# Flamingo-style gated cross-attention with an int8 feed-forward: the setup of K, V and the weights rearranged around the first chunk

**Profiler page.** The page is one execution under the profiler, slowest core; times in us unless marked ns, Lnnn a source line. Parts: engine busy times, 40 slices in busy tenths (PEclk is TensorE's granted clock), DMA queues, the critical chain, the costliest instruction groups (busy, mean ns, idle before and its releaser), DMA issues. The chain is left out here.

```text
span 1275.5 us, 18412 instructions
## 1 busy us (share of the span) xinstructions
PE 1139.5 (89%) x6227; PEld 707.5 (55%) x6274; DVE 899.8 (71%) x1305; ACT 708.2 (56%) x1134; POOL 648.4 (51%) x434
## 2 busy tenths in 40 slices
PE   5675999999999999999999757999999999798887
PEld 4354677777677777777777533434444444343333
DVE  3544677777777777777777646989899898555554
ACT  3454577777777677776766332454333333544442
POOL 4255777977788777887779520000000000266666
PEclk9787899999999999999999978999999999899999
DMA  7328356655655556555545335889666763699995
GB/s 251 160 19 225 72 143 163 145 142 143 156 136 141 155 152 153 124 135 134 126 105 96 84 120 175 275 246 264 238 222 234 242 217 138 229 370 364 346 361 213
DMA packets 269763, 236.47 MB, mean 185 GB/s; under 512 B 236031, under 2 KB 236543, under 8 KB 259072
## 3 DMA queue, kind: packets, MB, share of 16 engines
q1 hardware_dynamic: 269264, 231.84, 61.2%
q10 hardware_dynamic: 432, 3.78, 0.9%
HBM read 96.39 MB, written 83.49 MB: 141 GB/s over the span
## 5 line engine op out<-in xcount | busy, mean ns | idle before, releaser
L791 PE MATMUL work<-xqT,W_T 128*128 128x512 bf16 x992 | 231.7, 381 | 22.7 <-DMA xqT<-xq 15.0
L791 PEld LDWEIGHTS work<-xqT,W_T 128*128 128x128 bf16 x1024 | 96.9, 98 | 151.4 <-DVE hs L1408 24.4
L820 PE MATMUL work<-Wd_T,hq 128*128 128x512 bf16 x689 | 157.3, 384 | 16.5 <-DVE hq L1464 15.5
L539 POOL TENSOR_TENSOR Pl<-Pr,Ph 128x1232 f16<-128x1232 f32 x64 | 156.6, 2447 | 25.5 <-ACT Ph L923 25.5
L575 POOL PARTITION_ALL_REDUCE gmr<-gm x1 | 0.4, 354 | 329.5 <-DVE gm L1442 329.5
L1073 ACT ACTIVATE sil<-work,wsc 128x512 f32<-128x512 f32 x128 | 87.7, 686 | 124.4 <-PE work L791 111.5
L532 POOL TENSOR_TENSOR Pr<-Pr,r 128x1232 f32<-128x1232 f32 x64 | 144.1, 2252 | 5.0
L581 POOL TENSOR_TENSOR y<-y,x 128x1024 f32<-128x1024 f32 x32 | 111.4, 3481 | 68.1 <-DVE y L1470 68.1
L525 POOL TENSOR_TENSOR fd<-Pr 128x624 f32<-128x624 f32 x60 | 92.1, 1536 | 71.3 <-ACT Pr L915 71.3
L820 PEld LDWEIGHTS work<-Wd_T,hq 128*128 128x128 bf16 x704 | 67.8, 99 | 107.1 <-issue 30.7
L923 ACT ACTIVATE Ph<-Pr 128x1232 f16<-128x1232 f32 x64 | 78.8, 1232 | 83.3 <-POOL Pr L532 70.2
(11 more groups left out here) (164 smaller groups left out, 2457.4 us busy)
## 6 DMA issues: line engine op xcount, KB each, us to landing
hl<-h_dram SPq DMA_DIRECT2D x30, 1408.0 KB, 9.0
h_dram<-hs SPq DMA_DIRECT2D x60, 512.0 KB, 3.4
xs<-in_x SPq DMA_DIRECT2D x16, 1024.0 KB, 5.1
x_dram<-xs SPq DMA_DIRECT2D x16, 1024.0 KB, 5.0
x<-x_dram SPq DMA_DIRECT2D x16, 1024.0 KB, 5.3
out_x<-y SPq DMA_DIRECT2D x32, 512.0 KB, 5.4
h_dram<-hs SPq DMA_DIRECT2D x30, 384.0 KB, 2.9
kimg_dram<-Kimg SPq DMA_DIRECT2D x1, 4928.0 KB, 16.4
```

The costliest lines, as they stand in the source:

```text
L539: nc.gpsimd.tensor_tensor(by_head(Pl[:, n, :H * KEYS], KEYS), by_head(Pr[:, j, :]), by_head(Ph[:, n, :H * KEYS], KEYS), ALU.subtract).then ...
L791: last = nc.tensor.matmul(psum, W_T[:, k, kb, it * P:(it + 1) * P], xqT[:, half, kb, :], start=(kb == 0), stop=(kb == DB - 1))
L820: last = nc.tensor.matmul(work[:, 2 * half + s, :], hq[:, half, it, s * P:(s + 1) * P], Wd_T[:, it, :], start=(it == 0), stop=(it == IB - 1))
```

**Timings so far.**

- time, median of 3 (lowest to highest): 1276.89 us (1276.81 to 1277.57)
- profiled execution, its span: 1277.27 us, 1275.5 us
- PE, DVE, ACT, POOL busy: 1139.5, 899.8, 708.2, 648.4 us
- PE busy in 0 to 62, 62 to 130, 130 to 160 us: 38.03, 45.21, 29.41 us
- granted TensorE clock in the same stretches: 0.90, 0.78, 0.93 of full speed
- first product of the queries of chunk 0: 62.76 us
- first scores of chunk 0, of chunk 1: 75.56 us, 118.56 us

**Task.**

```python
# x (4, 2048, 512), ctx (4, 77, 512); H = 16 heads of 32; f32
def reference(...):
    q = split_heads(layernorm(x) @ wq.T + bq)
    k = split_heads(ctx @ wk.T + bk)
    v = split_heads(ctx @ wv.T + bv)
    s = where(mask == 0, -1e9, q @ k.T / sqrt(32))
    a = softmax(s) @ v
    x = x + tanh(g_xattn) * (merge_heads(a) @ wo.T + bo)
    xq = act_fake_quant(layernorm(x), clip_x)            # one scale for the whole tensor
    h = silu(xq @ fq(w_gate).T) * (xq @ fq(w_up).T)      # fq: weights rounded to int8, a scale per row
    return x + tanh(g_ffn) * (act_fake_quant(h, clip_down) @ fq(w_down).T)
```

**Change tried.** x of chunk 0 is loaded first and normalised first. K is computed into a compact tile `Kc` (all 128 rows, one block of columns per head group) in the banks of the scores, and 32 transfers place it into the zeroed image, those of the first batch entry first; three of the four images are then stored to DRAM, where all four were. Wv shares its place with those images and is loaded after the store. V's weights, V's rows, Wo and V's scale are worked between the scores of chunk 0; the maximum over the keys is made by a product with a tile of ones and no longer through DRAM. The image of V is zeroed by VectorE, no longer by GpSimd, and the split of V goes from GpSimd to ScalarE and VectorE. V's 25 placements are issued between the second and the third pair of P transposes of chunk 0. Each block of gate and up weights is worked one turn later, in turns 1 to 11.

```diff
+        Kc, _ = place(PT_at, ("Kc", [P, 2, DB, B * KEYS], f32r))
...
+        WvT, swv, _ = place(w_at, ("WvT", [P, DB, D], f32), ("swv", [P, DB, D], f32))
+        v_two, Vimg, bv_sb, _ = place(w_at, ("v_two", [KEYS, B, 2, D], fp16), ("Vimg", [P, B, 2, NP * DK], fp16),
+                                      ("bv_sb", [KEYS, D], f32))
...
+            load_x(0)
             sp.dma_start(swk[:], by_block(wk)).then_inc(wk_in, 16)
             for b in range(B):
                 sp.dma_start(sctx[:, image_of(b), :], ctx[b]).then_inc(ctx_in, 16)
-            sp.dma_start(swv[:], by_block(wv)).then_inc(wv_in, 16)
             sp.dma_start(swq[:], by_block(wq)).then_inc(wq_in, 16)
...
-            sp.dma_start(swo[:], by_block(wo)).then_inc(wo_in, 16)
-            load_x(0)
...
-            sp.wait_ge(x_loaded[0], 16)
...
             load_x(1)
-            sp.wait_ge(set_hi, 8)
-            sp.wait_ge(set_ev, 20)
-            sp.dma_start(kimg_dram, Kimg[:].rearrange("p b a g k -> p b (a g k)").bitcast(f32)).then_inc(kimg_out, 16)
-            sp.wait_ge(v_step, 1)
-            sp.dma_start(vm_dram.rearrange("(k a) -> k a", a=1), vm[:KEYS, 0:1]).then_inc(vm_out, 16)
-            sp.wait_ge(vm_out, 16)
-            sp.dma_start(vmb[:], vm_dram.partition_broadcast(P)).then_inc(vm_in, 16)
-            sp.wait_ge(v_split, 3)
-            sp.wait_ge(vzero, 1)
...
+            sp.dma_start(swo[:], by_block(wo)).then_inc(wo_in, 16)
+            sp.wait_ge(zero_made, 3)
+            sp.wait_ge(k_lo, DB)
+            for b in range(B):
+                for j in range(HG):
+                    rows = slice(j * DK, (j + 1) * DK)
+                    for part in range(2):
+                        sp.dma_start(Kimg[rows, image_of(b), part, :, j * KEYS:(j + 1) * KEYS].bitcast(f32),
+                                     Kc[rows, part, :, image_of(b) * KEYS:(image_of(b) + 1) * KEYS].bitcast(f32)
+                                     ).then_inc(k_placed if b else k_first, 16)
+            sp.wait_ge(k_placed, 16 * 2 * HG * (B - 1))
+            rest = slice(0, B - 1)
+            sp.dma_start(kimg_dram[:, rest],
+                         Kimg[:, rest].rearrange("p b a g k -> p b (a g k)").bitcast(f32)).then_inc(kimg_out, 16)
             sp.wait_ge(kimg_out, 16)
-            load_gate_up(0)
-            sp.wait_ge(v_placed, 16 * NP)
...
-            load_x(2)
-            load_x(3)
-            sp.wait_ge(v_out, 16)
+            sp.dma_start(swv[:], by_block(wv)).then_inc(wv_in, 16)
+            sp.dma_start(bv_sb[:], bv.partition_broadcast(KEYS)).then_inc(bv_in, 16)
+
+            def place_v():
+                sp.wait_ge(v_split, 2)
+                load_x(2)
+                sp.wait_ge(vzero, 1)
+                for n, (h, r) in enumerate(PARTS):
+                    a, b = max(h * KEYS, r * P), min((h + 1) * KEYS, (r + 1) * P)
+                    sp.dma_start(Vimg[a - r * P:b - r * P, :, :, n * DK:(n + 1) * DK],
+                                 v_two[a - h * KEYS:b - h * KEYS, :, :, h * DK:(h + 1) * DK]).then_inc(v_placed, 16)
+
+            def keep_v():
+                sp.wait_ge(v_placed, 16 * NP)
+                images = Vimg[:].rearrange("p b n d -> p b (n d)")
+                sp.dma_start(Vb[:].rearrange("p n d -> p (n d)"), images[:, image_of(0)]).then_inc(v_loaded, 16)
+                sp.dma_start(v_dram, images).then_inc(v_out, 16)
+                load_x(3)
+                sp.wait_ge(v_out, 16)
...
-                if 1 <= c < IB:
-                    sp.wait_ge(w_in, 16 * c)
-                    load_gate_up(c)
+                if 1 <= c <= IB:
+                    wait(sp, w_in, 16 * (c - 1))
+                    load_gate_up(c - 1)
...
                 for j in range(4):
+                    if c == 0 and j == 2:
+                        place_v()
                     transpose_p(c, j, 0)
                     transpose_p(c, j, 1)
-                if c < IB:
-                    transpose_gate_up(c)
+                if c == 0:
+                    keep_v()
+                if 1 <= c <= IB:
+                    transpose_gate_up(c - 1)
...
+            def keys():
+                pe.wait_ge(set_ev, 8)
+                for m in range(DB):
+                    for kb in range(DB):
+                        last = nc.tensor.matmul(score[:, m, :B * KEYS], WkT[:, kb, m * P:(m + 1) * P], ctxT[:, kb, :],
+                                                start=(kb == 0), stop=(kb == DB - 1))
+                    last.then_inc(k_mm, 1)
+
+            def value_weights():
+                pe.wait_ge(wv_in, 16)
+                pe.wait_ge(q_lo, DB)
+                transposed(swv, P, DB)
+
+            def value_rows(b):
+                pe.wait_ge(set_ev, 16)
                 psum = take()[:KEYS, :]
                 for kb in range(DB):
                     last = nc.tensor.matmul(psum, ctxT[:, kb, b * KEYS:(b + 1) * KEYS], WvT[:, kb, :],
                                             start=(kb == 0), stop=(kb == DB - 1))
                 last.then_inc(set_mm, 1)
-            pe.wait_ge(wo_in, 16)
-            transposed(swo, P, DB)
+
+            def value_bound():
+
+                psum = take()[:, :B]
+                pe.wait_ge(const_made, 3)
+                pe.wait_ge(v_top, B)
+                nc.tensor.matmul(psum, ones77[:], vm[:KEYS, :B], start=True, stop=True).then_inc(set_mm, 1)
...
             transpose_x(0, 0, DB)
+            keys()
             queries(0)
-            for half in range(6):
-                scores(0, half)
+            scores(0, 0)
+            scores(0, 1)
+            value_weights()
+            scores(0, 2)
+            scores(0, 3)
+            value_rows(0)
+            value_rows(1)
+            scores(0, 4)
+            scores(0, 5)
+            value_rows(2)
+            value_rows(3)
+            pe.wait_ge(wo_in, 16)
+            transposed(swo, P, DB)
+            value_bound()
             transpose_x(1, 0, DB)
             scores(0, 6)
...
+            act.wait_ge(pad_made, 3)
...
+            for kb in range(DB):
+                act.wait_ge(set_mm, 9 + kb)
+                nc_a.activation(WqT_hi[:, kb, :], work[:, kb, :], ACT.Copy).then_inc(set_hi, 1)
...
+            for m in range(DB):
+                act.wait_ge(k_mm, m + 1)
+                nc_a.activation(Kc[:, 0, m, :], score[:, m, :B * KEYS], ACT.Identity,
+                                bias=bk_sb[:, m:m + 1]).then_inc(k_hi, 1)
...
             for m in range(DB):
                 q_high(0, m)
...
             exps(0, 0)
...
+            exps(0, 1)
             p_high(0, 0)
-            exps(0, 1)
...
+            exps(0, 2)
             p_high(0, 1)
-            exps(0, 2)
+            for kb in range(DB):
+                act.wait_ge(set_mm, 21 + kb)
+                nc_a.activation(WoT_hi[:, kb, :], work[:, kb, :], ACT.Copy).then_inc(set_hi, 1)
+            act.wait_ge(v_step, 3)
+            act.wait_ge(set_mm, 20)
+            nc_a.activation(v_two[:, :, 0, :], v_sb[:], ACT.Copy, scale=vm[:KEYS, 7:8]).then_inc(v_split, 1)
             x_high(1, 0, DB)
             p_high(0, 2)
             q_high(1, 0)
             exps(0, 3)
             q_high(1, 1)
-            gate_up_units(0)
-            weight_bytes(0, 2, 2 * D, raw, wi8)
             p_high(0, 3)
             q_high(1, 2)
-            weight_cast(0, 2 * D, wi8, wbf)
             q_high(1, 3)
...
+            def value_rows(b):
+                dve.wait_ge(set_mm, 17 + b)
                 v.tensor_tensor(v_sb[:, b, :], work[:KEYS, b, :], bv_sb[:], ALU.add).then_inc(set_ev, 1)
...
+                dve.wait_ge(set_ev, 17 + b)
+                v.tensor_reduce(vm[:KEYS, b:b + 1], v_sb[:, b, :], AX.X, ALU.max,
+                                apply_absolute_value=True).then_inc(v_top, 1)
+
+            def value_scale():
+
+                dve.wait_ge(set_mm, 25)
+                v.tensor_reduce(vm[:, 4:5], work[:, 0, :B], AX.X, ALU.max).then_inc(set_ev, 1)
+                dve.wait_ge(set_ev, 25)
...
+                dve.wait_ge(v_split, 1)
+                v.scalar_tensor_tensor(v_two[:, :, 1, :], v_sb[:], vm[:KEYS, 7:8], v_two[:, :, 0, :],
+                                       ALU.mult, ALU.subtract).then_inc(v_split, 1)
...
             x_low(0, 0, DB)
             for m in range(DB):
+                dve.wait_ge(k_hi, m + 1)
+                v.scalar_tensor_tensor(Kc[:, 1, m, :], score[:, m, :B * KEYS], bk_sb[:, m:m + 1],
+                                       Kc[:, 0, m, :].bitcast(f32), ALU.add, ALU.subtract).then_inc(k_lo, 1)
...
+            for m in range(DB):
                 q_low(0, m)
             softmax(0, 0)
             softmax(0, 1)
+            for kb in range(DB):
+                plain(12 + kb, WvT[:, kb, :], work[:, kb, :])
+            v.memset(Vimg[:].rearrange("p b n d -> p (b n d)").bitcast(bf16), 0.0).then_inc(vzero, 1)
             softmax(0, 2)
+            softmax(0, 3)
             sums(0, 0)
-            softmax(0, 3)
```

(201 more changed lines are left out.)

6 lines of the change are left out of this document (removed).

**Outcome.** The kernel now needs 0.95% more time.

The changed kernel takes 1289.78 us, median of 4 runs (1288.01 to 1292.93), beside 1277.07 us (1276.81 to 1277.57) for the kernel before: a ratio of 1.0095, 95% interval 1.0074 to 1.0116. It is slower by about 0.95%. Ratios here are those of fast runs alone, with their 95% interval, and can differ by some 0.1% from the quotient of the medians. The profiled execution took 1289.12 us, with a span of 1287.3 us.

A forecast was written before the change was run, and what follows sets the result against it. TensorE is busy nearly always from chunk 0's V product, so its start bounds the kernel: K 34, Wv 74, V split 105, placements 130, product 139 us, 10 later than before, a little regained. Predicted 1286 us, range 1271 to 1298.

The forecast's parts named there:

- the start of the stretch in which TensorE is nearly always busy: Chunk 0's product with V, at 129.19 us before; the change can only move this moment, forecast about 10 us later.
- K ready at 34 us: K's compact parts ready near 34 us: x lands near 6.5 us, then norm, transposes and K products add some 27.
- Wv there at 74: After K: 32 placements 19 us, 3 to land, store of three images 12, Wv's load 5.8, giving 74 us.
- V split at 105: V's products, transposes, copies and softmax in between, bound and split, estimated at 31 us after Wv, giving 105 us.
- V's product at 139: 25 placements at 25.5 us reach 130; four P transposes at 1.4 each and V's load of 2.9 give about 139.
- 27 us from x to K: Norm, transposes and K products between x's landing near 6.5 us and K's compact parts, some 27 us.
- 31 us for V's work: V's products (15.3 us before) with transposes, copies, softmax in between, the bound and the split, estimated at 31 us.
- the last four P transposes: Chunk 0's four P transposes still behind V's placements on the chain, at 1.4 us each.
- under 1 us coming back after the product: A little regained after chunk 0's V product because chunk 1's scores and softmax would be further on by then.
- The strongest other side: K placements under 0.5 us each and V's at 0.7 bring V's product to about 122, kernel 1270; chance of faster 0.22.
- moving the gate and up weights by a turn costs nothing: Gate/up weights one turn later cost nothing, since chunk 11's turn had room.

**Why the prediction was right.**

**What sets the time.** The prediction said that the change acts only through the start of the stretch in which TensorE is nearly always busy, that is, through chunk 0's first product with V. That is shown. The product moved from 129.19 to 141.92 us, 12.73 us, and the time by 12.7 us. With K written straight into its image again, with Wv loaded early, and with only 5 of V's 25 placements made, it moved to 124.7, 122.1 and 130.1 us, and the kernels took 1274.8, 1268.1 and 1277.8 us; what came after the product took 1144 to 1149 us in all five.

**The main cause.** V's weights were put behind K on SyncE's queue. K's 32 placements took 20.8 us to issue, the store of three images 10.2 us, Wv's load 5.2 us, and TensorE stood for 24.7 us on Wv in the middle of chunk 0's scores. Loading Wv early and Wo in its place after the store, with the work on the engines in the same order but for one zeroing, made the changed kernel 21.7 us faster (1268.05 us against 1289.78), faster than the kernel before by 0.85%. The wait for Wv held up chunk 0's P as well: with only 5 of V's 25 placements made, the product still came at 130.1 us, behind P's last transpose, issued at 125.4.

**The sum.** Step by step the forecast was: K ready at 34 us, Wv there at 74, V split at 105, V's product at 139. Measured: 34.1, 71.7, 104.5 and 141.9. The two steps that it only estimated, 27 us from x to K and 31 us for V's work, took 28.4 and 32.7. K's placements cost 0.65 us each for the 0.6 taken; the store took 10.2 us for 12, V's placements 27.5 for 25.5, the last four P transposes 6.1 for 5.6, V's load 3.2 for 2.9. Several terms were off by 2 us with opposite signs, so that the split of V came within 0.5 us of the forecast is in part luck; what was too small is the end of the chain.

**What was discounted.** The forecast of 1286 us counted on under 1 us coming back after the product, since chunk 1's scores and softmax would be further on. The scores were not: they began at 118.36 us, 118.56 before, because chunk 0's had stood still for the wait for Wv and the work on V and Wo, and TensorE's program puts only two of their eight parts ahead of the product. In the profiled execution 0.9 us came back (the product 12.73 us later, the span 11.8 us longer), in the medians nothing; single executions spread by 5 us, so this is too small to judge. The difference of 3.8 us to the measured time is mainly the 2.9 us that the product came later than 139.

**The strongest other side.** It put K's placements at under 0.5 us and V's at 0.7, the product at 122 us and the kernel at 1270. They cost 0.65 and 1.10. By the forecast's own terms these prices give 128 us and not 122 (139 less 3 for K and 8 for V), and V's placements alone could not have done it: with only 5 of them made the product came at 130.1 us, later than in the kernel before. With K's placements gone altogether the kernel came to 1274.8 us, just under the kernel before, so that way was open but not at these prices.

**The weights one turn later.** The prediction said that moving the gate and up weights by a turn costs nothing. That is not quite shown: put alone into the kernel before, it measured 0.31% and 0.13% slower in two trials; undone in the changed kernel it gained nothing (1293.4 us against 1290.4). It is not the cause of the loss; its own price is between nothing and some 3 us.

**What the early x brought.** The first scores did come 31.7 us earlier (43.91 us for 75.56), and nothing of that reached the end: the wait of 24.7 us for Wv and the work on V and Wo lay between chunk 0's scores, and V ended last. With Wv early, V placed by products on TensorE instead of transfers, and K's products ahead of x's transposes, the same rearrangement gave 1251.05 us against 1280.20 beside it.

The Trainium skill, page "DMA: Bandwidth & Descriptors", section "Anatomy of one DMA — SWDGE (gpsimd) path", gives a transfer issued by GpSimd a fixed cost of about 2.0 us and puts most of it down to completion, not to setup. The figure agrees here with transfers from SyncE's queue: K's placements landed 2.0 us (median) after issue. But it was the issue that the chain paid, one transfer after the other: 20.8 us for K's 32 and 27.5 us for V's 25.

**What to carry to other kernels.**

Starting the first stage earlier is worth nothing if another input of the same later product ends last: before moving loads, follow each input of the first product of the steady stretch back to its issue. Small transfers in a row are a serial cost of the queue that issues them (0.65 and 1.10 us each here), and everything behind them, the transposes of another operand too, waits. If a buffer is shared with something that must first be stored, what is loaded into it inherits the store: here exchanging two weights' places was worth 21.7 us, and placing rows by products with a shifted identity a further 8 to 9 (1268.1 to 1260.1 us, or 0.9915 to 0.9845 of the kernel before, which ran beside each).

**What the runs showed of the hardware that was not expected.**

After its wait for Wv of 24.69 us TensorE ran the same 16 transposes in 3.68 us that it had run in 1.97 us for Wq; the granted clock over 46 to 75 us was 0.54, close to the lower of its two levels (1.2 of 2.4 GHz), so this wait cost 1.7 us more than its own length. The 25 placements of V took 25.3 to 25.5 us of the queue in the kernel before and 27.3 to 27.9 us in the changed kernel and its variants; what makes the 2 us wasn't tried. And the store of K's images took 10.2 us (10.2 to 11.2 in the variants) for three quarters of the data where the full one had taken 16.4 us before the change, which is less than in proportion; what had slowed it before wasn't tried.
